# First pair's x put on SyncE's queue ahead of the adapter ring, its two sequences found by a masked maximum; the B rows gathered in pairs 2 to 9; one base-weight split moved from GpSimd to VectorE

### What does this kernel compute?

```
# layer 0
w    = cond_weight[ids]                       # (32, 1024, 1024), one adapter matrix for each sequence
c    = einsum('bsi,boi->bso', x, w)
logits = c @ W_router.T                       # 8 experts, top 2, softmax weights made to sum to 1
h    = einsum('td,erd->ter', c, lora_A)       # 8 experts, rank 16
lora = einsum('ter,eor,te->to', h, lora_B, topk_weights) * 2
x    = x + c @ W_base.T + b_base + lora
# layer 1
m    = einsum('bct,bcd->bdt', x, mix[ids])    # 64x64 for each sequence
t    = gelu(m[:, perm] by head @ up) @ down   # 16 heads, 64 -> 256 -> 64, exact gelu
x    = x + t[:, unperm]
```

### What was edited?

- The sort finds the pair with the best score as before (a maximum, now kept in `top`). A comparison with that maximum masks two shifted views of the sorted keys, a second maximum takes the one key out of each, and `opening` holds the two sequence numbers and the adapter id; `opening_ok` is signalled before the rest of the sort runs.
- SyncE waits for `opening_ok`, not `lists_ok`, and issues x of pair 0 itself, on its own queue, ahead of the eight ring rows. ScalarE no longer issues it; it runs a small copy as soon as `ident` is there, copies the five W_base blocks, and only then waits for `lists_ok`.
- B and bias gathers are issued behind pairs t = 1 to 8 (0-based), not t = 4 to 11.
- The remainder of W_base block 4 is made by VectorE behind `route` of pair 14, not by GpSimd; all eight now count in `base_ok`.
- `turn_four` (16 VectorE transposes once in four pairs) has its first quarter moved into the pair before.

```diff
...
 CS = KT // 2
-SPLIT_ORDER = (0, 1, 2, 3, 5, 6, 7)
+SPLIT_ORDER = (0, 1, 2, 4, 3, 5, 6, 7)
 C_SLOT = 13
...
 TILE_PIECES = (range(0, 6), range(6, 11), range(11, 16))
-GATHERS = range(PAIRS // 4, PAIRS // 4 + KT)
+GATHERS = {j + 1: (j,) for j in range(KT)}
...
         cut = at(c_tok_at + 1792, "cut", [1, 1], I32)
+        top = at(c_tok_at + 1824, "top", [1, 1])
+        picked = at(c_tok_at + 3840, "picked", [1, 2, SEQS])
+        first_keys = at(c_tok_at + 288, "first_keys", [1, 2], I32)
         c_pair = at(c_tok_at + 4096, "c_pair", [P, KT, P])
...
         order = at(region(0.625), "order", [1, 5, SEQS], I32)
+        opening = at(region(0.03125), "opening", [1, 4], I32)
         ahead = at(region(0.03125), "ahead", [P, EXPERTS])
...
             sem(n) for n in ("ident_ok", "consts", "number_ok", "sorting", "placed_ok", "sorted_done", "order_ok"))
-        base_four_ok = sem("base_four_ok")
+        opening_ok = sem("opening_ok")
         loads_ok, lists_ok, tile_in, tile_turned, hw_turned_ok, hw_placed = (
...
             sp.dma_start(ids_sb[:, :], ids.rearrange("(a s) -> a s", a=1)).then_inc(ids_in, 16)
-            sp.wait_ge(lists_ok, 1)
+            sp.wait_ge(opening_ok, 1)
...
-                first = of_order(1, 0, 0, IDS - 1)
+                for z in range(2):
+                    seq = sp.value_load(opening[0:1, z:z + 1], min_val=0, max_val=SEQS - 1)
+                    sp.dma_start(x_in[:, 0, z, :, :], x_seq[bass.ds(seq, 1), :, :, :]
+                                 .rearrange("a p k t -> p (a k) t")).then_inc(x_in_in[0], 16)
+                first = sp.value_load(opening[0:1, 2:3], min_val=0, max_val=IDS - 1)
                 for k in range(KT):
...
                     gather(raw_tile[:, :], w_base, perm_sb[:, j:j + 1], tile_in)
-                if t in GATHERS:
-                    j = t - GATHERS[0]
+                for j in GATHERS.get(t, ()):
                     gather(b_rows[:, j, :], lora_b, perm_sb[:, j:j + 1], b_in)
                     gather(bias[:, j:j + 1], bias_rows, perm_sb[:, j:j + 1], bias_in)
-            pool.wait_ge(base_hi_ok, 5)
-            on_its_own()
-            pool.tensor_tensor(base_t[:, 4, 1, :, :], base_rows[:, 4, :, :], base_t[:, 4, 0, :, :].bitcast(F32),
-                               ALU.subtract).then_inc(base_four_ok, 1)
             pool.wait_ge(rows_ok, 2)
...
                 if early(g, j, 6) and j == 5:
-                    pe.wait_ge(base_ok, KT - 1)
+                    pe.wait_ge(base_ok, KT)
                 g1, j1 = (g, j - 1) if j >= 1 else (g - 1, STEPS - 1)
...
             act.sem_inc(hw_placed, 8)
-            act.wait_ge(lists_ok, 1)
-            load_x(0, 0)
+            act.wait_ge(ident_ok, 2)
+            nc.scalar.copy(th, ident[:, 0:1])
             for j in range(SOON):
                 base_copied(j)
+            act.wait_ge(lists_ok, 1)
             load_x(1, 1)
...
             act.wait_ge(b_tr, 1)
-            act.wait_ge(base_four_ok, 1)
+            act.wait_ge(base_ok, 4)
             for h in range(2):
...
                 if early(g, j, 1):
-                    act.wait_ge(base_ok, 4)
+                    act.wait_ge(base_ok, 5)
                     act.wait_ge(c_kept, PAIRS * 2)
...
                     up_leading(g, j)
-                    act.wait_ge(base_ok, 5)
+                    act.wait_ge(base_ok, 6)
                     act.wait_ge(hw_t_ok, (PAIRS - BATCHED) * 2)
...
                     hw_leading(g + 1)
-                    act.wait_ge(base_ok, KT - 1)
+                    act.wait_ge(base_ok, KT)
                     c_leading(g + 1, 0)
...
             sorted_by(nc.vector.tensor_tensor(equal[:, 1:SEQS], equal[:, 1:SEQS], sooner[:, 1:SEQS], ALU.mult))
-            sorted_by(nc.vector.reduce_max(cut[:, 0:1], equal[:, 1:SEQS], AX_X))
+            sorted_by(nc.vector.reduce_max(top[:, 0:1], equal[:, 1:SEQS], AX_X))
+            for z in range(2):
+                last = nc.vector.scalar_tensor_tensor(out=picked[:, z, 0:SEQS - 1], in0=equal[:, 1:SEQS],
+                                                      scalar=top[:, 0:1], in1=lists[:, z:z + SEQS - 1],
+                                                      op0=ALU.is_equal, op1=ALU.mult)
+            sorted_by(last)
+            sorted_by(nc.vector.reduce_max(first_keys[:, :], picked[:, :, 0:SEQS - 1], AX_X))
+            nc.vector.tensor_scalar(opening[:, 0:2], first_keys[:, :], SEQS - 1, None, ALU.bitwise_and)
+            nc.vector.tensor_scalar(opening[:, 2:4], first_keys[:, :], SEQ_BITS, None, ALU.logical_shift_right) \
+                .then_inc(opening_ok, 1)
+            sorted_by(nc.vector.tensor_copy(cut[:, 0:1], top[:, 0:1]))
             sorted_by(nc.vector.tensor_scalar(cut[:, 0:1], cut[:, 0:1], 2 * SEQS - 1, None, ALU.bitwise_and))
...
-            def turn_four(i):
-
-
-                dve.wait_ge(hw_ok, i * 4 + 4)
-                dve.wait_ge(hw_placed, i * 8 + 8)
-                for q in range(P // SQ):
+            def turn_four(i, qs):
+
+
+                if qs[0] == 0:
+                    dve.wait_ge(hw_ok, i * 4 + 4)
+                    dve.wait_ge(hw_placed, i * 8 + 8)
+                for q in qs:
                     for r in range(P // SQ):
...
                                                    hw_four[r * SQ:(r + 1) * SQ, :, q * SQ:(q + 1) * SQ])
-                last.then_inc(hw_turned_ok, 1)
+                if qs[-1] == P // SQ - 1:
+                    last.then_inc(hw_turned_ok, 1)
...
                     else:
-                        turn_four(i)
+                        turn_four(i, range(1, 4))
                     route(t, hw_four[:, (n + 1) % 4, :])
+                    if n == 2:
+                        turn_four(i, range(0, 1))
             pair(PAIRS - 3, 1)
...
                 base_rest(j)
-            seqs = last_seqs(dve)
             hw_turned(PAIRS - 3)
             route(PAIRS - 2)
+            base_rest(SPLIT_ORDER[3])
+            seqs = last_seqs(dve)
             out_of_acc(PAIRS - 1, 1)
-            base_rest(SPLIT_ORDER[3])
+            base_rest(SPLIT_ORDER[4])
             turned(PAIRS - 1)
...
                 if early(g, j, 1):
-                    dve.wait_ge(base_ok, 6)
+                    dve.wait_ge(base_ok, 7)
                 elif not late(g, j, XBUF):
...
                     route(PAIRS - 1)
-                    base_rest(SPLIT_ORDER[4])
+                    base_rest(SPLIT_ORDER[5])
                     c_rest(g, 0)
...
                 if early(g, j, 4):
-                    base_rest(SPLIT_ORDER[j + 3])
+                    base_rest(SPLIT_ORDER[j + 4])
                 if j == 5 and not late(g, j, STEPS):
```

### What does the profiler show before the change?

The page is one execution under the profiler, slowest core; times in us unless marked ns, Lnnn a source line. Parts: engine busy times, 40 slices in busy tenths (PEclk is TensorE's granted clock), DMA queues, the critical chain, the costliest instruction groups (busy, mean ns, idle before and its releaser), DMA issues.

```text
span 610.7 us, 13500 instructions
## 1 busy us (share of the span) xinstructions
PE 593.5 (97%) x4383; PEld 349.0 (57%) x4384; DVE 471.6 (77%) x1303; ACT 144.7 (24%) x290; POOL 128.5 (21%) x195
## 2 busy tenths in 40 slices
PE   4999999999998999989999999999999999999997
PEld 3344444344433444457767676767676767676773
DVE  3068778878887779698888897879987889887863
ACT  3100000200020002154333523225342325231324
POOL 4010002121111220060022231313131313131312
PEclk9999999999999999999999999999999999999999
DMA  8998998998999987111022222222232223231322
GB/s 264 407 394 315 309 301 293 325 312 301 315 409 402 355 310 254 44 59 39 17 65 90 74 87 71 87 71 91 63 94 68 88 64 97 62 93 60 94 72 86
DMA packets 43427, 106.90 MB, mean 175 GB/s; under 512 B 8450, under 2 KB 17666, under 8 KB 43394
## 3 DMA queue, kind: packets, MB, share of 16 engines
q1 hardware_dynamic: 30914, 76.04, 36.0%
q0 software_dynamic: 6784, 21.51, 10.6%
q10 hardware_dynamic: 5696, 8.95, 4.3%
HBM read 98.09 MB, written 8.39 MB: 174 GB/s over the span
## 4 chain that ended last, share of the span: by engine, by line
PE 86%; DVE 6%; DMA 4%; issue 1%; DVEq 0%; SPq 0%; ACTq 0%; POOL 0%; another core or an unknown queue 0%
PE wide L546 26%; PE bank L653 20%; PE bank L661 10%; PE bank L741 8%; PE wide L724 8%; PE y_wide L577 4%; DVE c_pair L1108 3%; DMA ring<-adapters_dram 3%; PE y_wide L699 3%; PE wide L561 2%; DMA x_in<-x_seq_dram 1%; PE bank L674 1%; PE bank L677 1%; PE bank L673 1%; PE bank L754 1%
## 5 line engine op out<-in xcount | busy, mean ns | idle before, releaser
L546 PE MATMUL wide<-ring,x_in 128*64 128x512 f32 x960 | 209.5, 592 | 1.8 <-DMA ring<-adapters_dram 1.5
L546 PEld LDWEIGHTS wide<-ring,x_in 128*64 128x64 f32 x960 | 73.0, 137 | 126.7 <-issue 126.7
L1306 DVE STREAM_TRANSPOSE x_tok<-xres 32x128 f32<-32x128 f32 x464 | 140.3, 302 | 6.0
L1108 DVE STREAM_TRANSPOSE c_pair<-wide 32x256 f32<-32x256 f32 x240 | 107.1, 446 | 39.5 <-issue 22.1
L955 ACT ACTIVATE act_sb<-wide 128x512 f32<-128x512 f32 x120 | 66.3, 608 | 191.3 <-PE wide L724 191.3
L653 PE MATMUL bank<-c_hi,base_t 128*128 128x512 f32 x384 | 102.3, 390 | 0.0
L430 POOL DMA_INDIRECT xres<-xT_dram,row_in x32 | 34.3, 1073 | 230.1 <-DVE out_sb L1296 226.8
L653 PEld LDWEIGHTS bank<-c_hi,base_t 128*128 128x128 f32 x384 | 71.9, 188 | 15.4
L661 PE MATMUL bank<-c_lo,base_t 128*128 (+1 forms) x256 | 78.0, 390 | 0.0
L468 POOL COPY c_all<-c_pair 128x512 f32 x30 | 19.4, 672 | 213.7 <-DVE c_pair L1108 213.7
L870 ACT ACTIVATE small<-small 128x1 f32<-128x1 f32 x16 | 3.2, 203 | 218.2 <-DVE small L1144 218.2
(11 more groups left out here) (166 smaller groups left out, 605.1 us busy)
## 6 DMA issues: line engine op xcount, KB each, us to landing
ring<-adapters_dram SPq DMA_DIRECT2D x128, 512.0 KB, 5.9
x_in<-x_seq_dram ACTq DMA_DIRECT2D x32, 256.0 KB, 4.9
down_sb<-down_dram SPq DMA_DIRECT2D x32, 128.0 KB
up_raw<-up_dram SPq DMA_DIRECT2D x62, 64.0 KB
ar_sb<-lora_a_router_dram ACTq DMA_DIRECT2D x1, 544.0 KB, 4.3
mix_sb<-mix_dram SPq DMA_DIRECT2D x32, 16.0 KB
xres<-xT_dram,row_in POOLq DMA_INDIRECT x32, 3.4
out_dram<-out_sb,row_out POOLq DMA_INDIRECT x28, 2.9
```

What stands on the lines that cost most here:

```text
L546: last = pe.matmul(acc[half][h][z * TOK:(z + 1) * TOK, :], x_in[:, half, z, k, :], ring[:, k, z, h * HALF:(h + 1) * HALF], start=(k == 0), ...
L1108: last = nc.vector.transpose(c_pair[r * SQ:(r + 1) * SQ, :, q * SQ:(q + 1) * SQ], wide[half][q * SQ:(q + 1) * SQ, :, :] .rearrange("p h (k ...
L1306: last = nc.vector.transpose(x1_tok[q * SQ:(q + 1) * SQ, :].rearrange("p (c f) -> p c f", f=P)[:, :, f * SQ:(f + 1) * SQ], xres[f * SQ:(f ...
```

### What were the times without the change?

| what | value |
| --- | --- |
| time, median of 3 runs | 611.54 us (610.62 to 611.82) |
| profiled execution, own time | 612.55 us |
| its span | 610.7 us |
| granted TensorE clock, mean | 0.999 |
| PE busy | 593.5 us (97%) |
| DVE busy | 471.6 us (77%) |
| ACT busy | 144.7 us (24%) |
| POOL busy | 128.5 us (21%) |
| moved by DMA | 106.90 MB, mean 175 GB/s |

### What was expected?

TensorE is busy 97% of the span, so time can only come from its few idle places: 611.5 - 1.2 (start) - 0.9 (end of adapter phase) - 0.2 (B gathers) = 609.2 us, range 607.9 to 610.8.

### Did it help?

The edit hardly moved the run time (-0.25%).

| | before | after |
| --- | --- | --- |
| median of 20 runs each | 611.09 us (610.31 to 613.13) | 609.73 us (609.09 to 611.87) |
| ratio after / before | | 0.9975, 95% interval 0.9968 to 0.9982 |
| profiled execution, own time | 612.55 us | 609.20 us |
| its span | 610.7 us | 607.2 us |
| PE busy | 593.5 us (97%) | 593.4 us (98%) |

By the ratio the change takes 1.5 us off (1.1 to 2.0). So 1.46 + 0.53 = 2.0 us of the difference are chance, and the question is which.

What follows compares the result with a forecast made beforehand.

Steps and rivals of the forecast that it cites:

- The start: Before pair 0: x lands by about 14 us, the last W_base transposes and filler release pair 0; 1.2 us off.
- The strongest way to the other side: Adapter phase: rows are drawn nearly as fast as they arrive, so an earlier start returns as ring-row waits; with VectorE's delay, 612.5 us.
- GpSimd's split: End of adapter phase: without it VectorE ends at least 1.2 us earlier and TensorE's 0.98 us wait goes; 0.9 us left.
- the added split: VectorE behind route, end of adapter phase: at most 1.4 us, mostly fitting while TensorE transposes; 0.1 us on the path.
- The forecast's other rival: VectorE's added split delays the results that the first steps need by its 1.4 us; with the returning ring wait, 612.5 us.
- The B gathers: Adapter phase: small gathers that, leaving the later pairs, may shorten a ring wait a little; 0.2 us off.
- The small transposes: Splitting them is worth next to nothing, since the idle time there is short; no term in the sum.

### Why was the prediction right about the direction and too large in its sum?

The prediction was 609.2 us, 2.3 us below the 611.5 us it started from (the median of 3 runs; that of 20 is 611.09). Measured were 609.73 us and a ratio of 0.9975 (0.9968 to 0.9982), which is 1.5 us off (1.1 to 2.0). The time lies in the forecast range of 607.9 to 610.8 us, and the kernel is 0.25% faster, just over the 0.2% to which the prediction gave a chance of 0.80. The forecast gain lies just outside the interval, because two of its terms were too large. The main cause of the gain is the earlier start of pair 0, by the traces 0.9 us, and the second the removal of GpSimd's split, 0.57 us.

- **The start: the mechanism was right, the term too large (1.2 us forecast, about 0.9 found).** It said that x would stop holding pair 0 and that the last W_base gather, its transposes and the filler matmuls would hold it instead. The trace after shows exactly that chain: gather landed at 15.05 us, transposes, filler, pair 0 at 16.99 us. But the baseline of 18.29 us was the latest of eight traces with the old start; their mean is 17.99 us, and the two traces with the new start have 16.99 and 17.16 us. That is 0.9 us. Two details missed. x was to land by about 14 us; it was complete at about 15 us at the earliest, which did no harm, as the transposes and the filler ended later. And the last gather was hoped to land some tenths earlier. With the new start TensorE began its transposes at 15.09 and 15.27 us; with the old one at 14.09 to 14.65 us in five traces and at 15.31 to 15.61 us in three, the trace before among them. So nothing shows an earlier landing; whether x on SyncE's queue delays the gather is open. In time: with only the start changed the kernel took 0.8 us less (0 to 1.65), and taking only it out of the changed kernel raised the ratio from 0.9975 to 0.9986, 0.7 us, though these two intervals overlap.
- **It was kept to the end.** The strongest way to the other side was that an earlier start would come back as a wait for ring rows. Call ring loss what pairs 8 to 10 take from router to router beyond two undisturbed pairs of 15.59 us each. With the start put back in the changed kernel the ring loss was 2.27 us, not less than the 1.69 us with the early start, and the time rose. SyncE's program requests a row when TensorE has freed its slot, so the requests move with TensorE.
- **GpSimd's split: the mechanism was right, the step on the added split missed (0.9 us forecast, 0.57 found).** Without it the operation of 1.41 us took 0.29, and the 0.98 us wait was gone, as forecast; from the router of pair 14 to the transposes of `hw_four` TensorE needed 1.07 us less (VectorE finished this chain 1.06 us earlier, not the 1.2 us or more of the forecast, which was still enough). The step that failed was "I count 0.1 us for it on the path" for VectorE's added split. It stands ahead of the copy of `c_tok` that TensorE needs next, TensorE waits 0.28 us for that copy, and from the transposes of `hw_four` to the router of pair 15 it needs 3.62 instead of 3.12 us: 0.50 us, not 0.1. The distance from the router of pair 14 to that of pair 15 fell from 11.31 to 10.74 us, to 10.74 or 10.75 in all three kernels without GpSimd's split, and was 11.29 to 11.31 in the seven with it. With that move alone the time was 0.4 us lower, with an interval that includes zero, so the 0.57 us is shown by the traces and not by the timed runs. (The forecast's other rival, that the added split would cost its whole 1.4 us, did not come: it cost the 0.50.)
- **Why one operation was so long.** It takes two inputs from SBUF, started at 266.61 us and ended at 268.02 us; GpSimd's subtraction ran from 264.69 to 268.00 us. It ended 0.02 us after GpSimd's did, with the work of a 0.29 us operation; the same operation took 1.40 or 1.41 us in all seven kernels with GpSimd's split and 0.29 in all three without. The Trainium skill, page "SBUF — State Buffer", section "Who interferes with whom", says that VectorE and GpSimd share a port pair under an exclusive lock, and that a VectorE instruction with two inputs in SBUF contends with a GpSimd instruction that reads SBUF: the ten traces agree. VectorE's three large splits ahead of the chain took 4.32 us with GpSimd's split beside the third of them and 4.32 us without it, so they gave nothing.
- **The B gathers: right that they shorten the ring waits, the size is uncertain (0.2 us forecast).** They were seen to act where they are issued while the DMA engines are full (share 1.0, about 400 GB/s, from 166 us on) and ahead of TensorE's waits for ring rows at 180 to 190 us. With all eight of B there the time rose by 1.4 us (0.7 to 2.1) and the ring loss was 4.17 us; with all eight issued behind pairs 2 and 3 the loss was 1.54 us. That makes 0.33 us a gather by the traces and, as the medians of these two kernels lie 1.97 us apart, 0.25 us by the timed runs. The change takes one from ahead of the waits (the one issued at 183.76 us), so some 0.3 us is an estimate for its share. But the share may be larger: with the B and bias gathers alone moved the time was 0.9 us lower (0.1 to 1.65), and the ring losses of the three kernels with the change's gathers are 1.62, 1.69 and 2.27 us, 0.7 us less in the mean than the 2.27 to 2.96 us of the four with B in its old place. Against that, a kernel with three gathers of B issued at least 5.8 us ahead of the end of the last wait, where the kernel before has two, had a ring loss of only 2.10 us. The Trainium skill, page "DMA: Bandwidth & Descriptors", section "Issuing engines are not separate DMA queues", says that transfers of all issuing engines interleave on the same 16 DMA engines; the ring's rows on SyncE's queue, pushed back by gathers on GpSimd's, agree.
- **The small transposes: right to count nothing.** The trace before showed 0.63 us lost beside them, in one pair. That loss was in one of seven traces of kernels that keep them whole. With only their split made the time was 0.5 us lower, from 1.35 lower to 0.4 higher: nothing that can be told.

The parts are 0.9 + 0.57 + about 0.3 = 1.8 us, inside the measured 1.1 to 2.0; with 0.7 us for the gathers they would be 2.2, just above it. The timed runs cannot decide: made alone, the four changes measured 0.8, 0.4, 0.9 and 0.5 us, together 2.6 us where all at once gave 1.5, and each of the four is uncertain by 0.8 to 1.0 us. What stays open is how much of the ring loss is the gathers' and how much is chance: each kernel has one trace, and with B in its old place alone the loss ranges over 0.7 us. Nor did any run move the third gather of W_base (`raw_tile`, 128 rows of 4 KB), which every kernel issues between 164.7 and 166.7 us, where the full stretch begins.

### What carries over to other kernels?

Ask of a trace first how far its own time lies from the median. Here a trace 1.46 us above its median showed places of idle time (a late x, a slow pair, a long ring wait) which were in part absent from other executions; a difference that recurs in every trace, such as 11.31 against 10.74 us, can be shown even where the timed runs cannot resolve it. When work moves from one engine to another to shorten a chain, look at which operation the other engine does next for the critical engine, for here the moved split stood ahead of that operation and gave back 0.50 of 1.07 us; putting it behind is the obvious next trial, which no run here made. What a small gather costs depends on when it is issued. In the kernel with all eight of B issued at 72 to 92 us, TensorE was busy for the whole of 64 to 96 us; ahead of a wait, while the DMA engines are full, each cost 1.5 to 2 times its bytes.

### What did the runs show of the hardware that was not expected?

- A gather of 128 rows of 512 B in a full stretch cost the stream of 512 KB ring rows 0.33 us by two traces and 0.25 us by the medians of the same two kernels, 1.5 to 2 times its share of the bytes at 400 GB/s.
- The eight kernels with the old start had the last W_base transposes begin anywhere from 14.09 to 15.61 us, and x of pair 0 released TensorE between 17.67 and 18.29 us, though their edits act only later.
- A VectorE operation on 128x8 elements with two inputs in SBUF took 1.41 us beside a GpSimd subtraction and 0.29 us without it, while the reduction ahead of it, with one input, took 0.16 us beside the same subtraction. In the changed kernel it is GpSimd's turn: its operation on one row index per partition, begun at 261.72 us beside VectorE's third split, took 1.19 us and ended 0.09 us after it, where the next one took 0.25 us.
